# Residual sums of two token tiles moved from VectorE to TensorE and ScalarE, and the mean subtracted in the norm's own instruction

## What was changed

For tiles 1 and 2 (`by_scalar`) the residual enters the projection's PSUM bank as a product with the identity. ScalarE copies the bank out and sums its rows, then squares and sums the squares; GpSimd works out the variance from both sums. Tiles 0 and 3 stay with VectorE. In all norms GpSimd subtracts the mean and multiplies by the inverse deviation in one instruction, where it made a bias of two small instructions first. The tables of places and the order of calls in the loops of ScalarE, VectorE and GpSimd are changed as well.

```diff
-FEED = (-5, -2, 2, 4)
-QKV_NORM = (-3, 1, 6, 8)
-
-W_ABS_AT = (-1, 0, 1, 2, 2, 3, 4, 4, 5, 5, 6, 6)
-W_ABS, W_SUM, W_QUANT = -1, 7, 10
+FEED = (-5, -3, 2, 3)
+QKV_NORM = (-3, 1, 5, 8)
+
+W_ABS_AT = (0, 0, 1, 2, 3, 3, 4, 4, 5, 5, 5, 6)
+W_ABS, W_SUM, W_QUANT = 0, 7, 10
...
-MLP_QUARTERS = (((16, True), (16, True), (16, False), (17, False)), ((19, True), (19, True), (19, True), (19, True)),
-                ((22, True), (22, False), (22, False), (23, True)), ((26, True), (26, False), (26, False), (27, False)))
+MLP_QUARTERS = (((16, True), (16, True), (16, False), (17, False)), ((19, True), (19, True), (19, True), (20, True)),
+                ((22, True), (22, False), (22, False), (23, True)), ((26, False), (26, False), (26, False), (27, False)))
...
+def by_scalar(t):
+
+    return t in (1, 2)
...
-    (-3, 0, "self_qk", 0, 0), (-3, 0, "self_qk", 0, 1), (-3, 4, "self_v", 0),
-    (-2, 2, "cross_kT", 0), (-2, 4, "self_qT", 0), (-2, 5, "self_kT", 0),
-    (0, 2, "self_qk", 1, 1), (0, 4, "self_qk", 1, 0), (1, 4, "self_v", 1),
-    (2, 2, "self_kT", 1), (2, 4, "self_qT", 1), (3, 5, "self_qk", 2, 0),
-    (4, 0, "cross_v", 1), (5, 4, "cross_v", 2), (6, 0, "self_qk", 2, 1),
-    (6, 3, "self_qk", 3, 0), (6, 4, "cross_kT", 1), (6, 4, "self_qk", 3, 1),
-    (7, 1, "cross_kT", 2), (7, 5, "self_kT", 2), (7, 7, "self_qT", 2),
-    (8, 0, "cross_v", 0), (8, 2, "cross_kT", 3), (8, 3, "self_v", 2),
-    (8, 4, "cross_v", 3), (8, 4, "self_v", 3), (9, 5, "self_kT", 3),
-    (9, 6, "self_qT", 3),
+    (-3, 0, "self_qk", 0, 0), (-3, 0, "self_qk", 0, 1), (-3, 5, "self_v", 0),
+    (-2, 2, "cross_kT", 0), (-2, 5, "self_qT", 0), (-2, 7, "self_kT", 0),
+    (0, 3, "self_qk", 1, 1), (0, 4, "self_qk", 1, 0), (1, 4, "self_v", 1),
+    (2, 5, "self_qT", 1), (3, 0, "self_kT", 1), (4, 6, "self_qk", 2, 0),
+    (4, 6, "self_qk", 2, 1), (4, 7, "cross_v", 1), (6, 0, "cross_v", 2),
+    (6, 3, "self_qk", 3, 0), (6, 4, "cross_kT", 1), (7, 1, "self_kT", 2),
+    (7, 2, "self_qT", 2), (7, 2, "self_qk", 3, 1), (7, 2, "cross_kT", 3),
+    (7, 4, "self_v", 3), (8, 1, "cross_kT", 2), (8, 3, "cross_v", 3),
+    (8, 4, "self_v", 2), (8, 6, "cross_v", 0), (9, 4, "self_kT", 3),
+    (9, 5, "self_qT", 3),
...
-        u[7 if x2_tile(s) == NT - 1 else 3].append(("x2T", x2_tile(s)))
-    for early, cell in ((True, 2), (False, 6)):
+        u[4 if x2_tile(s) == NT - 1 else 3].append(("x2T", x2_tile(s)))
+    for early, cell in ((True, 2), (False, 5)):
...
+                            if by_scalar(u[1]):
+                                if k:
+                                    pe.wait_ge(x1res_in, upto("x1res_in", u[1], 16))
+                                else:
+                                    pe.wait_ge(xres_in, upto("xres_in", u[1], 16))
+                                pe.matmul(ps[:], ident[:], x1res if k else xres[:], start=False, stop=False)
...
+                        if kind in ("self_out", "cross_out"):
+                            t, k = u[1], int(kind == "cross_out")
+                            if k:
+                                act.wait_ge(x2_out, upto("x2_out", t - 1, 16))
+                                act.wait_ge(pool_rows, upto("pool_rows", ("ln", t - 1, 5)))
+                            read(0, x2t if k else xres[:], ps[:], ACT.Copy, accum_out=row_sums[:, k, 0:1])
+                            act.wait_ge(shared_read, upto("shared_read", (u, 0)))
+                            if k:
+                                act.wait_ge(shared_full, upto("shared_full", ("x2T", t - 1)))
+                                act.wait_ge(pool_rows, upto("pool_rows", ("quant", t - 1, 2)))
+                            else:
+                                act.wait_ge(shared_full, upto("shared_full", ("feed", "x1", t - 1)))
+                            act.activation(rown[:] if k else x1n[:], x2t if k else xres[:], ACT.Square,
+                                           accum_out=row_sums[:, k, 1:2]).then_inc(squares, step("squares", u))
...
+                            top_sum(c - 1, 2)
                         elif k == 1:
                             rest_exp(c - 1, 3)
                             read_scales(s)
                         elif k == 2:
-                            top_sum(c - 1, 2)
                             top_sum(c - 1, 3)
                             cross_exp(c, 0)
                         elif k == 3:
+                            top_sum(c, 0)
                             cross_exp(c, 1)
                         elif k == 4:
                             rest_exp(c, 0)
                             self_exp(s, 0)
                             self_exp(s, 1)
                             rest_exp(c, 1)
-                            top_sum(c, 0)
+                        elif k == 5:
+                            top_sum(c, 1)
                         elif k == 6:
-                            top_sum(c, 1)
                             self_exp(s, 2)
                         elif k == 7:
+                            self_exp(s, 3)
                             cross_exp(c, 2)
-                            self_exp(s, 3)
                             cross_exp(c, 3)
...
-                        if t is None:
+                        if t is None or by_scalar(t):
...
+                        weight_scale(s)
                         row_scale(s)
-                        weight_scale(s)
                         top(c, 0, ROUND_2)
-                        mlp(s - 1, False)
                         down(s - 1)
                         top(c, 0, ROUND_3)
                         top(c, 1, FIRST_MAX)
+                        mlp(s - 1, False)
                         self_maxima(s, 0)
                         reciprocals(s + 1)
                         feed_stats_of(s + 1)
+                        top(c, 1, ROUND_1)
+                        if cross_tile(s) is None:
+                            cross_rows(s)
                         if cross_tile(s) is not None:
                             cross_rows(s)
-                        top(c, 1, ROUND_1)
                         top(c, 1, ROUND_2)
-                        if cross_tile(s) is None:
-                            cross_rows(s)
                         self_rows(s)
                         self_maxima(s, 1)
+                        top(c, 1, ROUND_3)
                         head_norm(s)
-                        top(c, 1, ROUND_3)
                         mlp(s, True)
...
-                        pool.tensor_tensor(col[:, 2:3], mvt[:, 0:1], col[:, 1:2], ALU.mult).then_inc(sem_, step(name, label(2)))
-                        pool.wait_ge(sem_, upto(name, label(2)))
-                        pool.tensor_scalar(col[:, 3:4], col[:, 2:3], -1.0, 0.0, ALU.mult, ALU.add).then_inc(sem_, step(name, label(3)))
-                        pool.wait_ge(sem_, upto(name, label(3)))
-                        return pool.tensor_scalar(dst, src, col[:, 1:2], col[:, 3:4], ALU.mult, ALU.add)
+                        return pool.tensor_scalar(dst, src, mvt[:, 0:1], col[:, 1:2], ALU.subtract, ALU.mult)
+
+                    def summed_norm(dst, src, r, sem_, name, label, base, ready):
+
+                        ready()
+                        pool.tensor_scalar(r[:, 2:3], r[:, 0:1], -1.0 / D, 0.0, ALU.mult, ALU.add).then_inc(sem_, step(name, label(base)))
+                        pool.tensor_scalar(r[:, 3:4], r[:, 0:1], 1.0 / D, 0.0, ALU.mult, ALU.add).then_inc(sem_, step(name, label(base + 1)))
+                        pool.tensor_scalar(r[:, 4:5], r[:, 1:2], 1.0 / D, 0.0, ALU.mult, ALU.add).then_inc(sem_, step(name, label(base + 2)))
+                        pool.wait_ge(sem_, upto(name, label(base + 2)))
+                        pool.tensor_scalar(r[:, 5:6], r[:, 2:3], r[:, 3:4], r[:, 4:5], ALU.mult, ALU.add).then_inc(
+                            sem_, step(name, label(base + 3)))
+                        pool.wait_ge(sem_, upto(name, label(base + 3)))
+                        pool.tensor_scalar(r[:, 6:7], r[:, 5:6], 0.0, EPS, ALU.max, ALU.add).then_inc(sem_, step(name, label(0)))
+                        pool.wait_ge(sem_, upto(name, label(0)))
+                        pool.tensor_tensor(r[:, 7:8], r[:, 6:7], minus_half[:, 0:1], ALU.pow).then_inc(sem_, step(name, label(1)))
+                        pool.wait_ge(sem_, upto(name, label(1)))
+                        return pool.tensor_scalar(dst, src, r[:, 3:4], r[:, 7:8], ALU.subtract, ALU.mult)
...
-                        low_parts(now[6] + now[7])
                         cross_bias(c, 0)
+                        silu(s - 1, False)
                         head_rstd(s)
-                        feed_ln(s + 1)
-                        silu(s - 1, False)
                         for j in (2, 3):
                             probability(c - 1, j)
-                        round_weights(s, 0)
+                        silu(s, True)
                         low_parts(now[0] + now[1] + now[2])
                         rows_quant(s)
                         norms(s)
```

(80 more changed lines are left out.)

## What the kernel has to compute

```python
x = x + self_attn(layernorm(x))        # x1: causal, q and k normalized per head
x = x + cross_attn(layernorm(x), ctx)  # x2: top 32 of 512 scores a row, softmax over them
x = x + mlp(layernorm(x))              # silu(gate) * up, 8-bit activations, ternary weights
# layernorm(x) = (x - mean) * rsqrt(mean((x - mean)**2) + 1e-5)
```

## Baseline

| | |
|---|---|
| median of 3 runs (lowest to highest) | 532.54 us (531.12 to 545.45) |
| the profiled execution | 533.02 us, slowest core's span 530.2 us |
| spans of the eight cores | 522.3 to 530.2 us |
| busy: TensorE, VectorE, ScalarE, GpSimd | 75%, 83%, 66%, 46% of the span |
| VectorE: MATCH_REPLACE8 into `wa` x224, MAX8 from `wa` x224 | 149.7 us, 143.2 us |

### Profiler output for the unedited kernel

How to read it: one execution, slowest core, us unless ns; L and a number is a source line. 1 busy time by engine, 2 the same in 40 slices (tenths; PEclk the granted TensorE clock), 3 DMA queues, 4 the chain that set the end, 5 groups by cost and what they waited for, 6 DMA issues and landing times. The chain is left out here.

```text
span 530.2 us, 8572 instructions; the slowest of 8 cores (522.3 to 530.2 us)
## 1 busy us (share of the span) xinstructions
PE 395.5 (75%) x2494; PEld 226.1 (43%) x2494; DVE 439.6 (83%) x954; ACT 350.4 (66%) x828; POOL 241.5 (46%) x325
## 2 busy tenths in 40 slices
PE   1989999978998667676979576677477571757875
PEld 1334444534444445344556345344363341524533
DVE  4625845459999999999999979999999799999361
ACT  1135762357769858999987799896466774748421
POOL 2065301513532372546446635482944964247611
PEclk9999989987999796866976776699858885887997
DMA  7997664332332332523404424001021100010010
GB/s 208 329 335 239 212 235 167 90 84 48 102 76 85 78 116 47 171 89 119 155 7 125 130 88 145 12 0 42 0 61 50 32 20 1 1 40 21 22 40 20
DMA packets 23245, 50.93 MB, mean 96 GB/s; under 512 B 5024, under 2 KB 13216, under 8 KB 19360
## 3 DMA queue, kind: packets, MB, share of 16 engines
q1 hardware_dynamic: 23200, 50.39, 31.1%
HBM read 38.82 MB, written 3.15 MB: 79 GB/s over the span
## 5 line engine op out<-in xcount | busy, mean ns | idle before, releaser
L1194 DVE MATCH_REPLACE8 wa<-top,wa 128x512 f32<-128x512 f32 x224 | 149.7, 676 | 0.0
L1187 DVE MAX8 top<-wa 128x8 f32<-128x512 f32 x224 | 143.2, 680 | 1.5 <-ACT wa L1066 1.4
L1591 POOL TENSOR_TENSOR wa<-wa 128x512 f32<-128x512 f32 x54 | 68.0, 1274 | 47.5 <-ACT wa L1087 47.5
L1053 ACT ACTIVATE PT<-bank 128x512 f32<-128x512 f32 (+3 forms) x128 | 65.6, 522 | 18.5 <-PE bank L749 18.4
L818 PE MATMUL bank<-ck_stack,cq_stack 128*128 128x512 f32 x64 | 38.2, 600 | 24.0 <-DMA cq_stack<-part 16.0
L749 PE MATMUL bank<-ident,wa 128*128 128x128 f32 x224 | 43.5, 331 | 14.0 <-ACT PT L1053 14.0
L846 PE MATMUL bank<-wa,xT 128*128 128x512 f32 x96 | 46.6, 621 | 3.8 <-DVE wa L1392 3.6
L907 PE MATMUL bank<-mlp,late 128*128 128x512 fp8e4 x128 | 34.4, 420 | 17.9 <-DVE late L1324 6.3
L1087 ACT ACTIVATE wa<-wa,cnb 128x512 f32<-128x512 f32 x56 | 39.5, 730 | 11.9 <-DVE wa L1194 11.8
L749 PEld LDWEIGHTS bank<-ident,wa 128*128 128x128 f32 x224 | 33.0, 172 | 24.9 <-issue 19.6
L1066 ACT ACTIVATE wa<-bank 128x512 f32<-128x512 f32 x56 | 34.1, 608 | 10.6 <-PE bank L818 10.4
(11 more groups left out here) (154 smaller groups left out, 799.7 us busy)
## 6 DMA issues: line engine op xcount, KB each, us to landing
stage<-in_mlp SPq DMA_DIRECT2D x24, 1024.0 KB, 5.8
ck_stack<-part SPq DMA_DIRECT2D x64, 64.0 KB, 2.0
wa<-in_wa SPq DMA_DIRECT2D x4, 768.0 KB, 9.9
cq_stack<-part SPq DMA_DIRECT2D x64, 48.0 KB, 2.0
late<-x_rows SPq DMA_DIRECT2D x8, 256.0 KB, 3.2
late<-in_x SPq DMA_DIRECT2D x4, 256.0 KB, 10.7
mlp<-in_ctx_t SPq DMA_DIRECT2D x1, 1024.0 KB, 9.9
mlp<-in_wck SPq DMA_DIRECT2D x1, 1024.0 KB, 11.7
```

The costliest lines, as they stand in the source:

```text
L1053: act.activation(PT[C.turned_into(label)][:, 0:n], turned_ps[C.bank_of(label)][:, 0:n], ACT.Copy).then_inc(turned_read, step("turned_read" ...
L1187: dve.max(top8[:, c % 2, j, r, :], src).then_inc(topk, step("topk", (c, r, "max", j)))
L1194: dve.match_replace(cW(c, j), top8[:, c % 2, j, r, :], src, REPLACED).then_inc(topk, step("topk", (c, r, "replace", j)))
L1591: pool.tensor_tensor(cS(m, j), cS(m, j), cW(m, j), ALU.subtract).then_inc(cprob, step("cprob", (m, j)))
```

## Measured

The kernel now needs 1.3% more time.

The changed kernel took 1.0129 times as long as the kernel before (95% interval 1.0077 to 1.0181), some 7 us. Its profiled execution took 536.4 us, its slowest core 534.5 us; the eight cores lie at 526.9 to 534.5 us. A second measurement gave 1.0116 (1.0071 to 1.016).

What follows compares the result with a forecast made beforehand. VectorE, searching the top 32 from 115 to 485 us, was taken to set the pace. 532.5 less 6.2 spared, plus about 1.5 for ScalarE, gave 527.8 us; predicted 527.5 us, range 520 to 534.

Steps and rivals of the forecast that it cites:

- the small instructions that GpSimd loses and gains: GpSimd loses two small instructions in the unchanged norm and has four more in the new one, off VectorE's path; unpriced.
- The step that VectorE's saving shortens the kernel nearly one for one: From 115 to 485 us, VectorE's spared residual adds and norm statistics shorten the span nearly one for one: 6.2 us.
- ScalarE's cost: From 210 to 260 us, where ScalarE is full, one product's 1.6 us may return as VectorE's wait; about 1.5 us.
- The reorder: Reordered units, feeds and searches change no work, may close or open VectorE's waits; counted as nothing, few microseconds either way.
- TensorE's product: One more product on TensorE for each residual moved, about 608 ns, with room for it: busy 37.80 of 50 us.
- The rival: ScalarE's four chains delay its exponentials where full; VectorE loses 6.2 us and 3 more: 536 us; no separate chance given.

## Review

### Why the prediction was wrong

It forecast 527.5 us, 1 per cent faster, with a range of 520 to 534 us; measured were 539.07 us in the median of four runs, 536.4 us in the profiled execution, and a ratio of 1.0129, slower. A group of heads, below, is one of the sixteen stretches of the span in which VectorE finds the top 32 scores of four heads.

- **The main cause is GpSimd's new norm instruction, which the forecast did not price.** It counted the small instructions that GpSimd loses and gains, off VectorE's path, and put nothing down for the long one that was rewritten. That went from 0.76 us (multiply, add) to 2.08 us (subtract, multiply) on 128x512 values, in each of twelve norms. With the subtraction alone exchanged for the addition of the negative mean, it took 0.76 us, and the kernel went from 1.0116 to 1.0011 of the time before: 5.6 us. The new norm alone, put into the kernel before, brought it to 1.0102 of its time.
- **Off the path it was not.** VectorE needs the normalized row for its maximum at a fixed place in its search; its idle time there was 0.6 us before, 3.7 us in the change and 0.1 us with the addition. The two groups of heads in which these waits lay went from 25.9 to 23.5 us and from 26.3 to 23.9 us with the addition, which is 4.8 of the 5.6 us.
- **The step that VectorE's saving shortens the kernel nearly one for one failed too.** VectorE's busy time did fall by 5.4 us, against 6.2 forecast, and where the first two moved products lie the saving came out: the third group of heads went from 23.4 to 21.8 us and the seventh from 25.4 to 23.9 us (medians of the eight cores). But with the norm's instruction mended the kernel stood at 1.0011 (0.997 to 1.0052): at the end nothing of it was left. Other groups had grown, the fourth from 21.8 to 24.2 us and the fifth from 21.8 to 27.3 us in the change. In the fifth VectorE had the same 22 us to do, while ScalarE worked without a pause; VectorE's waits for ScalarE's scores and sums of exponentials grew on the slowest core from 3.9 to 11.9 us.
- **ScalarE's cost was put at 1.5 us.** Its work was sized rightly, 6.6 us against 6.4 forecast. What came back was more: on a chip whose cores stood at a granted TensorE clock of about 0.81, the new order with the move took some 2 to 7 us more than the new order alone at like clocks, so that there the move cost time on the whole. ScalarE, which works in program order, also stood idle for 5.4 us and 3.1 us before its copies until the projections were done; that these waits are the cost is not shown, as part of them lies in the two groups that became shorter.
- **The reorder was counted as nothing.** Alone, with the former norm and without the move, it took 538.37 us on a chip where the kernel before took 547.93 us, so it was no cost there. Within the search it moved more than the few microseconds that were allowed for: the thirteenth group of heads fell from 25.8 us before to 20.8 us, with the order alone and in the change alike, and the fifth took 27.4 us on the slowest core with the order alone, as in the change. So the longer fifth group cannot be put down to the move alone. With the move alone it took 25.9 to 28.1 us and with neither 25.1 to 25.3 us, on that chip and at clocks that differ; how much is the order's and how much the move's stays open.
- **TensorE's product was sized at half.** The forecast read 608 ns for one record as one product; the four identity products are eight records and took 5.3 us, 1.3 us each.
- **The rival came near the measured time by luck.** It said 536 us: ScalarE's chains would cost the whole gain and 3 us more. The gain was lost, how far for that reason stays open, and the loss beyond it was the norm's instruction, which the rival did not have.

### What to carry to other kernels

An instruction that replaces several is priced by a row with the same operations in the same order on the same engine; where the trace has none, it is measured alone before the sum. A saving on the engine that sets the pace is followed stretch by stretch to the end: here it came out where the work was taken away and was gone later, where another engine was full. A change of several parts is split before it is judged: here one operation hid that the rest came out even.

### What the runs showed of the hardware

GpSimd's instruction with two operands per row on 128x512 32-bit values took 762 to 770 ns as multiply and add, 762 to 765 ns as add and multiply, and 2072 to 2094 ns as subtract and multiply in most groups (2367 and 2370 ns in two groups of two). So it is the subtraction, not the order of sum and product. The Trainium skill (GPSIMD Engine Reference, section 3.1, "Elementwise — side-by-side cycle accounting") puts 512 elements in a tight loop, at best, at 768 ns; the rows with an addition agree, at 762 to 770 ns, and those with the subtraction stand at 2.7 times that.

The time went with the granted TensorE clock: the kernel before took 532.54 us on a chip where its cores stood at about 0.86 of full speed, and 547.93 us on one where they stood at about 0.80. Two versions of the change without the subtraction, which do nearly the same work, came out at 1.0011 on the first of these chips and at 0.9868 on the second. By cores at a like clock: at 0.85 to 0.87 those of the change without the subtraction took 523.5 us and those of the kernel before 524.5 us, at 0.81 to 0.82 they took 533.8 us and 540.2 us. So these kernels' ratio at one clock did not hold at the other; why the kernel before lost more at the lower one was not followed.
